# First attention with routing: the work of each step in another order

**Trace summary.** How to read it: one execution, slowest core, us unless ns; L and a number is a source line. 1 busy time by engine, 2 the same in 40 slices (tenths; PEclk the granted TensorE clock), 3 DMA queues, 4 the chain that set the end, 5 groups by cost and what they waited for, 6 DMA issues and landing times. The chain is left out here.

```text
span 1067.9 us, 21967 instructions
## 1 busy us (share of the span) xinstructions
PE 910.1 (85%) x7928; PEld 764.7 (72%) x7928; DVE 656.8 (61%) x1649; ACT 515.9 (48%) x1145; POOL 366.6 (34%) x373
## 2 busy tenths in 40 slices
PE   2997799999998549999729999999999999947766
PEld 2565577787787438888518999898999999943334
DVE  4425588978888312241127677777777776647867
ACT  2312476657655301115334555555564656537664
POOL 2100244556565439200045443525354433200000
PEclk9768899979888669999957999999999999977779
DMA  8400100000000056753000000000000000000002
GB/s 186 127 17 10 71 2 2 7 7 13 12 13 13 17 176 208 265 178 119 22 11 17 7 12 1 11 0 9 0 8 3 3 0 1 2 1 1 1 17 69
DMA packets 32136, 43.76 MB, mean 41 GB/s; under 512 B 9240, under 2 KB 26210, under 8 KB 32068
## 3 DMA queue, kind: packets, MB, share of 16 engines
q1 hardware_dynamic: 21776, 32.29, 10.4%
q0 software_dynamic: 8880, 10.50, 3.4%
q10 hardware_dynamic: 1412, 0.05, 0.1%
HBM read 34.14 MB, written 9.04 MB: 40 GB/s over the span
## 5 line engine op out<-in xcount | busy, mean ns | idle before, releaser
L1599 ACT ACTIVATE ta_o_hi<-ps 128x276 fp32r<-128x276 f32 x256 | 99.1, 404 | 146.0 <-PE ps L1525 146.0
L1542 PE MATMUL ps<-ta_o_hi,tied_w_hi 128*128 128x276 f32 x512 | 159.6, 312 | 0.0
L1746 DVE TENSOR_TENSOR ta_o_lo<-ps,ta_o_hi 128x276 fp32r<-128x276 f32 x256 | 105.3, 445 | 87.0 <-ACT ta_o_hi L1599 86.2
L1543 PE MATMUL ps<-ta_o_lo,tied_w_hi 128*128 128x276 f32 x512 | 148.6, 290 | 0.0
L1544 PE MATMUL ps<-ta_o_hi,tied_w_lo 128*128 128x276 f32 x512 | 148.4, 290 | 0.0
L1858 POOL TENSOR_TENSOR ta_e<-ta_e,ta_rc 69x552 f32<-69x552 f32 x64 | 70.9, 1108 | 163.2 <-DVE ta_rc L1732 163.1
L1542 PEld LDWEIGHTS ps<-ta_o_hi,tied_w_hi 128*128 128x128 f32 x512 | 97.1, 190 | 5.5 <-issue 3.9
L1543 PEld LDWEIGHTS ps<-ta_o_lo,tied_w_hi 128*128 128x128 f32 x512 | 97.2, 190 | 0.0
L1544 PEld LDWEIGHTS ps<-ta_o_hi,tied_w_lo 128*128 128x128 f32 x512 | 97.0, 189 | 0.0
L1068 POOL TENSOR_TENSOR at_e<-at_e,at_rc 69x552 f32<-69x552 f32 x64 | 69.6, 1108 | 79.2 <-DVE at_rc L1004 79.2
L1523 PE MATMUL ps<-ta_at_hi,ta_xhi 69*128 69x276 f32 x256 | 78.6, 307 | 5.6 <-DVE H L1752 3.8
(11 more groups left out here) (287 smaller groups left out, 2151.9 us busy)
## 6 DMA issues: line engine op xcount, KB each, us to landing
w<-in_L_ffn_W SPq DMA_DIRECT2D x16, 1024.0 KB, 7.5
ex_tied_w<-in_L_attn_weight POOLq DMA_DIRECT2D x4, 1024.0 KB, 10.7
img_hi<-in_x SPq DMA_DIRECT2D x4, 576.0 KB, 11.0
expert_rows<-zero SPq DMA_DIRECT2D x4, 552.0 KB
wide<-expert_rows SPq DMA_DIRECT2D x8, 276.0 KB
expert_outputs<-ex_y SPq DMA_DIRECT2D x8, 276.0 KB
img_lo<-in_x SPq DMA_DIRECT2D x2, 576.0 KB, 17.5
out<-H SPq DMA_DIRECT2D x8, 144.0 KB
```

Source lines behind the costliest of these rows:

```text
L1542: pe.matmul(o, w_hi, o_hi, start=(g == 0 and t == 0), stop=False)
L1543: pe.matmul(o, w_hi, o_lo, start=False, stop=False)
L1599: return act.activation(dst, src, ACT.Copy)
L1746: dve.tensor_tensor(ol[g % 2][:, :, c, o:o + NT], vb[:, j, 0:CW].rearrange("p (h t) -> p h t", h=4), oh[g % 2][:, :, c, o:o + NT], ALU.sub ...
```

**Starting point.**

| what | value |
|---|---|
| median of 3 runs | 1074.03 us (1066.93 to 1075.39) |
| profiled execution, its own time | 1069.71 us |
| its span | 1067.9 us |
| PE busy in the span | 910.1 us (85%) |
| DVE busy | 656.8 us (61%) |
| ACT busy | 515.9 us (48%) |
| POOL busy | 366.6 us (34%) |
| 234 to 262 us, 28 us within the stage: PE / DVE / ACT / POOL busy | 25.77 / 25.40 / 19.35 / 17.79 us |
| granted clock there | 1.00 |
| 206 to 234 us: PE busy, granted clock | 26.63 us, 0.76 |
| softmax divisions of the stage run | from 122.2 to about 351 us |

**Computes.**

```python
h = h + _L0_attn_ref(_layernorm(h, axis=-1), w_qkv, w_proj, b_proj)
h = h + _L0_ffn_ref(_layernorm(h, axis=-1), Wr, W1, W2)

# attention
q, k, v = (qkv[0], qkv[1], qkv[2])
attn = jax.nn.softmax(jnp.einsum('bhqd,bhkd->bhqk', q, k) * SCALE, axis=-1)
out = jnp.einsum('bhqk,bhkd->bhqd', attn, v)
return jnp.einsum('bnc,cd->bnd', out.transpose(0, 2, 1, 3).reshape(B, N, C), w_proj) + b_proj

# routing
probs = jax.nn.softmax(xf @ Wr, axis=-1)
eidx = jnp.argmax(probs, axis=-1)
onehot = jax.nn.one_hot(eidx, E, dtype=jnp.int32)
rank_all = jnp.cumsum(onehot, axis=0) - onehot
keep = rank < cap
```

**Change tried.** The order within a step changes on every engine, and the loop variables become one number n. The statistics and the shift of the layernorm for routing take pair n-1 in step n instead of n-2, and those for attention pair n+3 instead of n+2. The logits take pair n-3, ahead of the projection. The row turn comes behind the keys, the exponentials and sums of the second sample are split by half, and the scatters stand between the two samples' divisions. The work itself is the same.

```diff
 PE
-                turn(i, q, 0, 0)
-                if q == 1 and at_least(i, 2):
-                    ranks(i - 2, use(i, q, RK))
-                if prev:
-                    project(bi, bq, use(i, q, PROJ))
...
-                weigh(i, q, 1)
-                if at_least(i, 1):
-                    turn_rows(i - 1, q, use(i, q, RT))
-                if nxt:
...
-                    scores(ni, nq, 1)
-                if two_on:
-                    heads_of(q, K, use(i, q, K))
-                if at_least(i, 1):
-                    logits(q, use(i, q, RT), use(i, q, LG))
+                turn(n, 0, 0)
+                if n >= 3:
+                    logits(n - 3)
+                if n >= 1:
+                    project(n - 1)
+                if places_in(n) is not None:
+                    ranks(places_in(n))
+                turn(n, 0, 1)
+                if n < LAST:
+                    values(n + 1)
+                weigh(n, 0)
+                if n < LAST:
+                    scores(n + 1, 0)
+                if n >= 1:
+                    back(n - 1)
+                turn(n, 1, 0)
+                if n + 2 < PAIRS:
+                    turn_tokens(n + 2)
+                turn(n, 1, 1)
+                if n + 2 < PAIRS:
+                    heads_of(n + 2, Q)
+                weigh(n, 1)
+                if n < LAST:
+                    scores(n + 1, 1)
+                if n + 2 < PAIRS:
+                    heads_of(n + 2, K)
+                if n >= 2:
+                    turn_rows(n - 2)
 ACT
-                turned(i, q, 0, 0)
...
-                turned(i, q, 0, 1)
-                exps(i, q, 1)
+                turned(n, 0, 0)
+                if n >= 3:
+                    logits_sb(n - 3)
+                exps(n, 1, 0)
+                if places_in(n) is not None:
+                    ranks_sb(places_in(n))
+                turned(n, 0, 1)
+                exps(n, 1, 1)
...
 DVE
-                less_max(i, q, 1)
-                ln_stats(i, q, two_on)
-                if q == 0 and at_least(i, 2):
-                    choice(i - 2, use(i, 1, LG, 2))
-                if q == 1 and at_least(i, 2):
-                    places(i - 2, use(i, q, RK))
-                sums(i, q, 1)
-                ln_shift(i, q, two_on)
-                if prev:
-                    add_proj(bi, bq, use(i, q, BACK))
-                if nxt:
-                    less_max(ni, nq, 0)
-                    sums(ni, nq, 0)
+                less_max(n, 1)
+                sums(n, 1, 0)
+                if choice_in(n) is not None:
+                    choice(choice_in(n))
+                sums(n, 1, 1)
+                if places_in(n) is not None:
+                    places(places_in(n))
+                if n >= 1:
+                    add_proj(n - 1)
+                ln_stats(n)
+                if n < LAST:
+                    less_max(n + 1, 0)
+                ln_shift(n)
+                if n < LAST:
+                    sums(n + 1, 0, 0)
+                    sums(n + 1, 0, 1)
 POOL
-                if two_on or at_least(i, 1):
-                    ln_rstd(i, q, two_on)
-                norm(i, q, 1)
-                if nxt:
-                    norm(*after(i, q), 0)
-                if two_on:
-                    by_parity(q, use(i, q, K))
-                if q == 1 and at_least(i, 2):
-                    scatter(i - 2, 0)
-                if q == 0 and at_least(i, 3):
-                    scatter(i - 3, 1)
+                norm(n, 1)
+                ln_rstd(n)
+                if scatter_in(n) is not None:
+                    scatter(*scatter_in(n))
+                if n < LAST:
+                    norm(n + 1, 0)
+                if n + 2 < PAIRS:
+                    by_parity(n + 2)
 behind the last step, DVE
-            choice(GROUPS - 2, use(LAST // 2, 1, LG))
-            ln_stats(PAIRS // 2, 0, False)
-            ln_shift(PAIRS // 2, 0, False)
-            places(GROUPS - 2, use(PAIRS // 2, 0, RK))
-            add_proj(LAST // 2, 1, use(PAIRS // 2, 0, BACK))
-            ln_stats(PAIRS // 2, 1, False)
-            ln_shift(PAIRS // 2, 1, False)
-            choice(GROUPS - 1, use(PAIRS // 2, 1, LG))
-            places(GROUPS - 1, use(PAIRS // 2 + 1, 0, RK))
+            choice(GROUPS - 2)
+            add_proj(LAST)
+            ln_stats(PAIRS)
+            places(GROUPS - 2)
+            ln_shift(PAIRS)
+            choice(GROUPS - 1)
+            places(GROUPS - 1)
```

More of the change, by code:

```diff
@@ L558, in attention @@
         s_T, s_te, s_PV, s_xa = (sem(f"s_at_{n}") for n in ("turned", "turned_sb", "pv", "out_sb"))
-        s_xm, s_lg, s_dl, s_ca, s_oh, s_rks, s_cb, s_sl = (
-            sem(f"s_rt_{n}") for n in ("x", "logits_sb", "less", "choice_step", "onehot", "ranks_sb", "place_step", "slot"))
+        s_xm, s_dl, s_ca, s_oh, s_cb, s_sl = (
+            sem(f"s_rt_{n}") for n in ("x", "less", "choice_step", "onehot", "place_step", "slot"))
         s_sc = [sem(f"s_rt_scattered{q}") for q in range(2)]
@@ L570, in attention, with fills @@
         BANK = {HT: 0, K: 0, PROJ: 0, RT: 0, Q: 1, V: 1, BACK: 1, LG: 1, RK: 1}
[L571 to L578, removed]
+        def fills():
+            yield from ((HT, 0), (Q, 0), (K, 0), (V, 0), (HT, 1), (Q, 1), (K, 1))
+            for n in range(PAIRS + 1):
+                if n >= 3:
+                    yield LG, n - 3
+                if n >= 1:
+                    yield PROJ, n - 1
+                if places_in(n) is not None:
+                    yield RK, places_in(n)
+                if n < LAST:
+                    yield V, n + 1
+                if n >= 1:
+                    yield BACK, n - 1
+                if n + 2 < PAIRS:
+                    yield from ((HT, n + 2), (Q, n + 2), (K, n + 2))
+                if n >= 2:
+                    yield RT, n - 2
+            yield from ((LG, LAST - 1), (RT, LAST), (LG, LAST), (RK, GROUPS - 1))
@@ L579, in attention, with choice_in, places_in, scatter_in @@
+        def choice_in(n):
+            return n // 2 - 2 if n % 2 == 0 and n >= 4 else None
+        def places_in(n):
+            if n == PAIRS:
+                return GROUPS - 2
+            return (n - 5) // 2 if n % 2 == 1 and n >= 5 else None
+        def scatter_in(n):
+            return ((n - 5) // 2, (n - 5) % 2) if n >= 5 else None
         place, count = {}, [0, 0]
-        for what, n in filled_by:
-            place[what, n] = count[BANK[what]]
+        for what, of in fills():
+            place[what, of] = BANK[what], count[BANK[what]]
@@ L582, in attention @@
             count[BANK[what]] += 1
[L584 to L619, removed]
@@ L621, in ln, with row, drained, filled @@
-        def ln(i, q):
-            return i * 2 + (q + 3)
+        def row(n, j):
+            return xm[:, 2 * n + j, :]
+        def drained(eng, what, of):
+            b, c = place[what, of]
+            eng.wait_ge(s_drained[b], c + 1)
+        def filled(eng, what, of):
+            b, c = place[what, of]
+            eng.wait_ge(s_full[b], c + 1)
+            return mb[b]
+        def done(x, what):
+            x.then_inc(s_drained[BANK[what]], 1)
+        def ln(n):
+            return n + 4
@@ L625, in group, with ln_part @@
+        def ln_part(n):
+            return slice(0 if n + 3 < PAIRS else 2, 4 if n >= 1 else 2)
         def group(t, g):
-            return t[:, bass.ds(g * RG, RG)]
+            return t[:, g * RG:g * RG + RG]
         block = ctx.enter_context(nc.Block())
@@ L640, in _, with fill, full, turn_tokens @@
         def _(pe):
[L641 to L648, removed]
+            def fill(what, of):
+                b, c = place[what, of]
+                if c > 0:
+                    pe.wait_ge(s_drained[b], c)
+                return mb[b]
+            def full(x, what):
+                x.then_inc(s_full[BANK[what]], 1)
+            def turn_tokens(n):
+                pe.wait_ge(s_hn, n + 1)
+                b = fill(HT, n)
                 for j in range(2):
@@ L651, in turn_tokens, with heads_of @@
                         o = W2T * c + NT * j
[L652 to L656, removed]
+                        x = pe.transpose(b[:, o:o + NT], hn[n % 2][:, j, 128 * c:128 * c + 128], k.ident[0:NT, 0:NT])
+                full(x, HT)
+            def heads_of(n, what):
+                drained(pe, HT, n)
+                b = fill(what, n)
                 for m in range(2):
@@ L659, in heads_of, with values, scores @@
                         x = pe.matmul(b[:, W2T * m:W2T * m + W2T], k.wqk[:, c, what - Q, 128 * m:128 * m + 128],
[L660 to L664, removed]
+                                      hT[n % 2][:, c, :], start=(c == 0), stop=(c == 1))
+                full(x, what)
+            def values(n):
+                b = fill(V, n)
                 for j in range(2):
                     for c in range(2):
-                        x = pe.matmul(b[0:NT, D * j:D * j + D], hT[q][:, c, NT * j:NT * j + NT], k.wv[:, c, :],
```

(306 more changed lines are left out.)

173 lines of the change are left out of this document (36 added, 137 removed).

**Predicted.** It took the four-engine loop through VectorE's sums and POOL's division to bind: about 1.3 us a step, 18 us over 14 full steps, less 2 at the stage's end, +16 us: 1090 us, 1066 to 1103 in 8 of 10.

**Outcome.** Slower: a run takes 4.9% more time than it did.

The changed kernel takes 1123.18 us as the median of 4 runs (1115.23 to 1130.31), the kernel before 1072.53 us in the runs beside it. The ratio is 1.0486 with a 95% interval of 1.0438 to 1.0535: slower by 4.9%. The profiled execution took 1117.48 us.

The account below looks back on a forecast made before the run.

Parts of the forecast that it names:

- a loop through four engines: Each step: PE's turns, VectorE's add, maxima and sums, POOL's division, next first turn; statistics join it, 2.1 us.
- the loop closes through the sums and POOL's division: Between steps: VectorE's sums, then POOL's division (2.17 us for two), were said to precede the next first turn.
- The term of the sum, 1.3 us a step for 15.3 to 15.5: Per step: 2.1 + 0.5 + 0.2 less slack of 0.8 + 0.76, about 1.3 us more than 14.05.
- The slack that the sum took off: Spare time in the loop, about 0.8 us before the turn and 0.76 before the sums, subtracted from the added work.
- The logits, 0.5 us a step: On PE, logits move ahead of the projection and so onto the loop, 0.5 to 0.6 us.
- its new place as a gain only: On PE, keys no longer stand behind the row turn, counted among the small waits freed; no separate size given.
- 2 us less at the end of the stage: End of the stage: one layernorm less stands behind the last projection, 2 us taken off.
- PE's freed waits could win: Rival: loop keeps its slack, PE's freed waits of some 0.7 us a step give 1061 us; faster by over 1%: 0.14.

**Why the prediction was right in its direction, and wrong in its loop and its size.**

The prediction had 1.3 us more a step, +16 us in all, and gave 1066 to 1103 us; measured were 1123.2, about 50 more than before. The main cause of the 50 us is one place in VectorE's order: the layernorm statistics, which stood where they delayed nobody, now stand between the residual add and the next maxima. With them put back (and with them only their shift and POOL's power), and all the rest of the change kept, the kernel took 1061.6 us in place of 1123.2. With the same statistics of the same pairs, only behind the next maxima and sums, it took 1073.5.

**That the statistics come onto a loop through four engines, about 2.1 us a step.** Right, and the main cause. In the changed kernel the statistics run from 176.00 to 177.93 us, 1.9 us, and the maxima start right behind them.

**That the loop closes through the sums and POOL's division.** Wrong. It closed one operation earlier: the scores have one PSUM buffer, PE waits for the differences behind the maxima (12 waits in twelve steps, 23.9 us, none listed before), and all that PE has in its order from there to the turn back, 10.1 us, follows (165.16 to 175.25). With the keys, 1.21 us of PE's work, moved ahead of that wait, the kernel took 1097.7 us and a step at full clock 15.41 us in place of 15.80, though it held 0.34 us of other work of PE that the step of 15.80 lacks; PE then waited for the division in nine of the twelve steps, which it had not been listed to do in the changed kernel. So the way that the prediction named was there, some tenths shorter than the one that bound. That it alone sets the 15.41 us is not shown.

**The term of the sum, 1.3 us a step for 15.3 to 15.5.** Too small: at full clock the step is 15.80 us against 14.05, so 1.75 more and not 1.3. The slack that the sum took off (0.8 and 0.76 us) was read ahead of the turn and ahead of the sums, so it belonged to the other way round the loop.

**The clock.** The prediction had no term for it, and this is the larger part of the miss. A new wait of about 2 us on PE in every step was followed in most of them by a stretch at the low level, 1.2 GHz; the granted clock over twelve steps went from 0.92 to 0.84. Because PE's work lies on the loop, all that it does at the low level lengthens the step: the projection took 3.85 us in place of 2.13. When the wait was filled by computing the keys three times more, 3.1 us of useless work a step, the clock stayed at 1.00 and the kernel took 1101.6 us, 21.5 less. An estimate of the shares in the twelve steps, with the one step measured at full clock for all: they would take 12 times 15.80, or 189.6 us, and those before 167.2 (12.93 and 13.65 for the first two, then 14.06). So 22.4 of the 40.6 us are the longer loop, where the prediction's 1.3 a step made 15.6, and 18.2 what the clock cost more than before, where it had nothing. (The step of 15.80 is one without the ranks, 0.34 us of PE in five of the twelve steps; counted in, they would move up to 1.7 us from the clock's share to the loop's.)

**The logits, 0.5 us a step.** About right in size: in the step at full clock they hold back the projection from 168.52 to 169.04, 0.52 us, within PE's stretch of the loop. The row turn that now stands ahead of them, behind the keys, is on the loop too, with a wait of 0.58 us for the keys' copy; the prediction had counted its new place as a gain only. No run takes either out of the loop alone, and with the statistics put back both stand there and a step takes 14.1 us.

**2 us less at the end of the stage.** About right: from the division of the last pair's first sample to the first transfer of the next stage it was 46.6 us (338.05 to 384.66) and is 44.8 (383.87 to 428.63). No run changes that alone.

**That PE's freed waits could win.** Not in the way that was meant. With the statistics put back the kernel is 0.9% faster than before, but its steps are no shorter than those of the kernel before at full clock (14.1 us), and PE's listed waits over twelve steps are longer, 14.7 us against 9.8. What it gains in them is that the clock stayed at 1.00 where the kernel before had 0.92.

What stays open is which event makes the clock fall. It fell behind ten of the eleven waits of 2.0 to 2.1 us, and filling the wait kept it up. But the kernel before shows 0.78 in the window of 274 to 276 us although no single wait of PE just ahead was longer than 0.43 us (it was busy for 1.27 of the 2 us before), and with the statistics put back PE waits more in all at a clock of 1.00. The sum of the waits does not tell the kernels apart. Nor is it shown why the later stages took 3.8 us more: all of it lies in the last stretch of the kernel (71.7 us from 1044.0 on, 67.9 from 1000.0 on before), where the granted clock was 0.79 in place of 0.83.

**What to carry to other kernels.**

Before an operation is moved in an engine's order, list the loops that close from one step to the next, through every single buffer and not only through the data: what stands behind the release of a single PSUM buffer on PE belongs to the loop, with all of PE's work up to the next hand-over. An operation that nobody needs soon goes behind the one that frees such a buffer; here 2 us a step in the wrong place cost 50 to 60 us in all. And where TensorE is near its limit, price a new wait twice, once as a wait and once at the lower clock for what follows.

**What the runs showed of the hardware.**

- Useless matmuls made the kernel faster: 3.1 us of them in a step, in place of a 2.0 us wait, brought the granted clock from 0.84 to 1.00 over twelve steps and the time from 1123.2 to 1101.6 us.
- A wait of 2.0 us in a stage where PE is otherwise nearly always busy was followed at once by the low level (0.96 in the 2 us of the wait, 0.50 in the 2 us behind it), and ten of eleven such waits ended so; behind one, of 2.03 us too, the clock stayed at 1.00.
- The low level costs close to the full factor on long groups: 16 records of the projection took 3.85 us against 2.13.
